# Four conditional layers on one core: tile 0 passes the front as two units of 256 tokens, its MLP begins with half-wide chunks, the bias columns come by small DMAs, and the loads are reordered

## The chip, the cores and the metric

The kernel runs on one core of a Trainium2 chip. Its time is the device time of one execution in microseconds (us). The kernel before takes 242.04 us, the median of three runs (241.72 to 242.17). The engines are called as the profile calls them: PE is the matrix engine and PEld its weight loads, DVE the vector engine, ACT the scalar engine, POOL the general one, SP the one that only issues DMAs. ACT and POOL issue DMAs too.

## What is computed

x is 2 batches of 1,024 tokens of width 256, in float32. Every batch has its own index into the weights of each layer.

```python
x = x + (x @ W0[subj].T + b0[subj])                       # layer 0
h = relu(x @ W1[lang] + b1[lang])                         # 256 -> 64, layer 1
s = x + (h @ W2[lang] + b2[lang])
x = x + layernorm(s) * gamma[lang] + beta[lang]
h = gelu(x @ fc1_w.T + fc1_b)                             # 256 -> 1024, layer 2
x = x + concat(h @ fc2_w.T + fc2_b, h @ experts_w[e].T + experts_b[e])
h = relu(x @ (wi + 2*low rank of subj).T)                 # 256 -> 1024, layer 3
x = x + h @ (wo + 2*low rank of subj).T
```

## The kernel before

**Arithmetic.** Nearly every product is made of three matmuls: each operand is split into a rounded high part (ACT copies it to fp32r) and a low part (DVE or POOL subtracts the high one), and `exact` (L640 to L644) adds high by high, high by low, low by high. So each operand costs a pass on ACT and one on DVE before PE can use it. Matmuls on float32 itself stand in the trace as two records each.

**Tiles and phases.** The 2,048 tokens are four tiles of 512. A tile passes a *front* (layers 0 and 1), then an MLP with the weights of layer 2, then one with those of layer 3. `PHASES` gives the order of the eight MLPs; each has 8 chunks of 128 hidden channels. A chunk is a round: `up` g makes 128 hidden channels of 512 tokens (6 matmuls of 128x512, 2 for the high part, 4 with a low part), ACT turns them into the high part and the whole (L990, L993; with GELU in layer 2), DVE makes the low part (`hid_lo`), and `down` g adds to `acc` (6 matmuls). `down` stands `LAG` = 2 rounds behind `up`.

**The front of a tile** is a chain of stages over engines. `x_in`: PE turns x, ACT and DVE make its high and low part. `w_fold`: PE multiplies layer 0's weights, with 1 added on the diagonal (`w_diag`), into layer 1's first weights, so that `l1a` can begin from x. `b0` and `b_fold`: PE turns the bias rows b0 and b1 into columns and folds them. `l1a`, `h1`, `h1_lo`: the 64 hidden channels, twice side by side. `l0`, `x1_copy`: layer 0's result, 24 matmuls of 128x256 a tile. `w_adapt`: ACT copies the second weights of layer 1 and a bias row, behind the sum of the rows b0 and b2 that POOL makes at L1199 (L923, L925), and POOL makes their low parts. `l1b`, `s`: second product and sum. `stats`, `centre`, `x2_tok`: layer norm on DVE, with a power on POOL. `ln_out`: PE turns the result; `x2_hi` (ACT, L950), `x2_lo` (DVE, L1105) and `x2` (ACT) are what the MLP reads. `up` of a phase's first chunk waits for `x2_lo`.

**Weights** come in pieces. `w_plain`: PE turns a piece into PSUM (8 transposes, but 4 for `w0`), `w_hi` (ACT, L910) and `w_lo` (DVE) split it. `fc2_0` alone is copied a second time by ACT (L917) so that POOL can make its low part. `fc1_0` serves chunks 0 to 3, `fc1_1` chunks 4 to 7; both halves of fc2 serve every `down`.

**What sets the order.** `make_plan` (L49) writes one list, `PLAN`, and every engine walks it and does its own part of each stage, in that order and with waits on semaphores. The list has a prologue written out by hand and then, for each round g, `up` g, `hid_lo` g-1, whatever `put(g, ...)` has set there, and `down` g-2. Each PSUM area is given to a stage of the list by `PROLOGUE_AREA` and `make_areas` and is free again when the stage before has been read. `KEEP_WARM` (L39) is how many matmuls on the identity PE does for nothing ahead of `ln_out` 0 and of `w_fold` 0. SP issues the loads of the start in an order of its own (from L567), ACT issues the first tile of x, layer 1's first weights and fc1_0.

## Time and profile before

| | |
|---|---|
| median of 3 runs | 242.04 us |
| the profiled execution | 241.84 us, its span 240.2 us |
| PE busy in the span | 230.4 us, 96% |
| DVE, ACT, POOL busy | 135.1, 112.2, 33.6 us |
| HBM read, written | 10.24 MB, 2.10 MB |

Times are from the span's start. A chain row gives the start of a piece, its length and what ran in it, back from the last instruction of the program. A timeline row gives start, length, engine, line, operation, destination and sources, how many records, and in brackets the idle time ahead of it with what ended it. "PEclk" is the clock that was granted to PE as a share of 2.4 GHz, so 0.50 is 1.2 GHz.

### The profile page before, as it was taken

The numbers are of one execution on the slowest core, as the hardware profiler recorded it, in microseconds if no ns is written. First come the engines' busy times: TensorE is split into PE (matmuls) and PEld (weight loads), VectorE is DVE, ScalarE is ACT, GpSimd is POOL, SyncE is SP. The second block draws the span as 40 slices with busy tenths as digits, with TensorE's granted clock in tenths as the row PEclk, the third lists the DMA queues.
The fourth block names the chain that finished last, engine by engine and source line by source line (L and its number), as shares of the span: only waits on it lengthen the run. The fifth ranks groups of instructions, "written<-read, shape, count | busy, mean of one in ns | idle before, by whom it ended". The sixth has DMA issues, their size and how long they took to land.

```text
span 240.2 us, 3173 instructions
## 1 busy us (share of the span) xinstructions
PE 230.4 (96%) x1116; PEld 190.3 (79%) x1116; DVE 135.1 (56%) x220; ACT 112.2 (47%) x180; POOL 33.6 (14%) x30
## 2 busy tenths in 40 slices
PE   7997999997999999999999999999999999999993
PEld 7896888875888888888888888888888888888881
DVE  1459458947677856953747719932744472234222
ACT  2477685486645763145466633145455351111211
POOL 4125000302003443100000000100033421000000
PEclk9999799999999999999999999999999999999999
DMA  5796573644576540000050000000320000005002
GB/s 139 200 300 88 73 110 108 110 69 65 86 122 81 76 97 0 0 0 3 0 87 0 0 4 1 0 0 0 58 32 0 0 3 0 0 0 80 10 0 87
DMA packets 60977, 12.55 MB, mean 52 GB/s; under 512 B 55946, under 2 KB 60386, under 8 KB 60962
## 3 DMA queue, kind: packets, MB, share of 16 engines
q1 hardware_dynamic: 59234, 11.16, 25.4%
q10 hardware_dynamic: 1600, 1.18, 1.7%
q8 instruction: 9, 0.15, 0.2%
q14 instruction: 6, 0.05, 0.1%
q0 software_dynamic: 128, 0.01, 0.0%
HBM read 10.24 MB, written 2.10 MB: 51 GB/s over the span
## 4 chain that ended last, share of the span: by engine, by line
PE 92%; ACT 3%; DVE 3%; issue 1%; POOL 0%; POOLq 0%; ACTq 0%
PE hid_ps L642 13%; PE hid_ps L644 12%; PE hid_ps L643 12%; PE acc L642 12%; PE acc L643 12%; PE acc L644 12%; PE pairs L647 4%; PE acc L651 1%; PE pairs L749 1%; PE pairs L750 1%; PE pairs L748 1%; PE pairs L651 1%; PE pairs L761 1%; PE pairs L731 1%; PE pairs L762 1%; PE pairs L726 1%
## 5 line engine op out<-in xcount | busy, mean ns | idle before, releaser
L995 ACT ACTIVATE hid_hi<-hid_ps 128x512 fp32r<-128x512 f32 x32 | 19.1, 597 | 57.9 <-PE hid_ps L644 57.9
L1141 DVE SCALAR_TENSOR_TENSOR hid_lo<-hid_ps,hid_hi 128x512 fp32r<-128x512 f32 x32 | 22.0, 687 | 31.0 <-ACT hid_hi L995 31.0
L990 ACT ACTIVATE hid_hi<-hid_ps,bias 128x512 fp32r<-128x512 f32 x32 | 22.0, 688 | 35.5 <-PE hid_ps L644 35.4
L642 PE MATMUL hid_ps<-res_hi,fc_hi 128*128 128x512 f32 x64 | 25.8, 404 | 3.5 <-DVE res_lo L1105 3.5
L1016 DVE TENSOR_TENSOR hid_lo<-hid,hid_hi 128x512 fp32r<-128x512 f32 x32 | 22.1, 690 | 12.4 <-ACT hid L993 12.3
L644 PE MATMUL hid_ps<-res_hi,fc_lo 128*128 128x512 f32 x64 | 25.8, 404 | 0.0
L643 PE MATMUL hid_ps<-res_lo,fc_hi 128*128 128x512 f32 x64 | 25.8, 402 | 0.0
L642 PE MATMUL acc<-hid_hi,fc_hi 128*128 128x512 f32 x64 | 25.7, 402 | 0.0
L642 PE MATMUL acc<-hid_hi,wo_hi 128*128 128x512 f32 x64 | 25.6, 400 | 0.0
L642 PE MATMUL hid_ps<-res_hi,wi_hi 128*128 128x512 f32 x64 | 25.4, 397 | 0.0
L643 PE MATMUL acc<-hid_lo,wo_hi 128*128 128x512 f32 x64 | 25.4, 396 | 0.0
L644 PE MATMUL hid_ps<-res_hi,wi_lo 128*128 128x512 f32 x64 | 25.4, 396 | 0.0
L644 PE MATMUL acc<-hid_hi,wo_lo 128*128 128x512 f32 x64 | 25.4, 396 | 0.0
L643 PE MATMUL hid_ps<-res_lo,wi_hi 128*128 128x512 f32 x64 | 25.3, 396 | 0.0
L643 PE MATMUL acc<-hid_lo,fc_hi 128*128 128x512 f32 x64 | 25.3, 396 | 0.0
L644 PE MATMUL acc<-hid_hi,fc_lo 128*128 128x512 f32 x64 | 25.3, 396 | 0.0
L993 ACT ACTIVATE hid<-hid_ps,bias 128x512 f32<-128x512 f32 x32 | 21.8, 682 | 0.0
L642 PEld LDWEIGHTS hid_ps<-res_hi,fc_hi 128*128 128x128 f32 x64 | 12.2, 191 | 7.0 <-issue 4.1
L1184 POOL TENSOR_TENSOR wi_lo<-merged,wi_hi 128x1024 fp32r<-128x1024 f32 x4 | 9.6, 2403 | 47.0 <-ACT wi_hi L979 47.0
L1191 POOL TENSOR_TENSOR rstd<-var_eps,mhalf 128x4 f32<-128x4 f32 x4 | 4.6, 1138 | 82.4 <-DVE var_eps L1084 82.4
L1132 DVE TENSOR_TENSOR merged<-pairs,raw 128x1024 f32<-128x1024 f32 x8 | 9.8, 1225 | 8.8 <-PE pairs L731 5.0
L644 PEld LDWEIGHTS hid_ps<-res_hi,fc_lo 128*128 128x128 f32 x64 | 12.3, 192 | 3.0
(149 smaller groups left out, 417.5 us busy)
## 6 DMA issues: line engine op xcount, KB each, us to landing
out_dram<-out_tok SPq DMA_DIRECT2D x24, 64.0 KB, 2.0
raw<-in_L_cond_fc_w_dram SPq DMA_DIRECT2D x2, 512.0 KB, 5.3
raw<-in_L_cond_wi_dram SPq DMA_DIRECT2D x16, 64.0 KB, 2.3
raw<-in_L_cond_wo_dram SPq DMA_DIRECT2D x32, 32.0 KB, 2.0
x_tok<-in_x_dram SPq DMA_DIRECT2D x16, 64.0 KB, 2.5
x_tok<-in_x_dram ACTq DMA_DIRECT2D x1, 512.0 KB, 3.5
raw<-in_L_cond_weight_dram SPq DMA_DIRECT2D x2, 256.0 KB, 2.9
raw<-in_L_cond_fc_w_dram ACTq DMA_DIRECT2D x1, 512.0 KB, 3.9
```

The costliest lines, as they stand in the source:

```text
L642: mm(dst, w_hi, a_hi, start=start, stop=False)
L643: mm(dst, w_hi, a_lo, start=False, stop=False)
L644: return mm(dst, w_lo, a_hi, start=False, stop=stop)
L647: return nc.tensor.transpose(dst, source, ident[0:source.shape[0], 0:source.shape[0]])
L651: mm(bank[:, 0:P], ident[:], ident[:], start=True, stop=True)
L990: fn(dst, hid_ps[:, arg % 2], ACT.Gelu, bias=bias_fc1(j)).then_inc(hid_hi_s, 1)
L993: fn(hid[:, n % 2], hid_ps[:, arg % 2], ACT.Gelu, bias=bias_fc1(j)).then_inc(hid_full, 1)
L995: fn(dst, hid_ps[:, arg % 2], ACT.Relu).then_inc(hid_hi_s, 1)
L1016: return v.tensor_tensor(lo, whole, hi.bitcast(F32), ALU.subtract)
L1132: v.tensor_tensor(merged[:, n % 2], source, raw[:, SLOT[(0, arg[1])]], ALU.add).then_inc(summed, 1)
L1141: v.scalar_tensor_tensor(out=hid_lo[:, s], in0=hid_ps[:, arg % 2], scalar=0.0, in1=hid_hi[:, s].bitcast(F32), op0=ALU.max, op1=ALU.subtrac ...
L1184: return g.tensor_tensor(lo, whole, hi.bitcast(F32), ALU.subtract)
```

## The change

**Units.** Tile 0 passes the front as two *units* of 256 tokens (`UNITS`), the others stay one unit each, so tile 1 is now unit 2, tile 2 unit 3 and tile 3 unit 4. Every stage of the front has a unit as its argument. PSUM is given out by banks of 512 instead of areas of 1,024 (`PROLOGUE_BANKS`).

**Rounds.** The chunks 0 to 3 of the first MLP are done for unit 0 (rounds 0 to 3), then for unit 1 (rounds 4 to 7), each 256 tokens wide; chunks 4 to 7 follow 512 wide (rounds 8 to 11), and all later rounds are numbered four higher than before. `EARLY_DOWNS` says which `down` stands in which of the first rounds. The three stages of the low-rank weights of batch 0 (`lora_a`, `lora_t`, `lora_b`) go from rounds 2, 2 and 6 to rounds 11, 12 and 13; tile 1's `x_in` goes from the prologue into round 4.

**Low part of fc1_0** in two steps: `w_lo` for chunks 0 and 1 before `x2_tok` 0, `w_lo2` for chunks 2 and 3 after `x2_lo` 0.

**Bias columns.** b0 and b1 are loaded as columns, one element to a partition, by three DMAs, instead of as rows that PE turns; stage `b0` is gone. **Fold** 64 wide: `w_fold` multiplies with the 64 columns once, and ACT and DVE write them twice. **Loads.** x of tile 0 in two DMAs; fc1_0 goes from ACT's queue to SP's, ahead of b1 and b2; layer 1's second weights (`adapt_loads`) go from SP to ACT; tile 1's x goes behind fc2_1 and fc1_1. **Keep-warm** matmuls: 4 ahead of `ln_out` 0, 1 ahead of `w_fold` 0, 4 more ahead of `up` 0.

```diff
-KEEP_WARM = 10, 3
+KEEP_WARM = 4, 1, 4
...
+TOKENS = 512
+
+
+UNITS = [(0, 0, 2), (0, 2, 4), (1, 0, 4), (2, 0, 4), (3, 0, 4)]
+HALF_UNITS = (0, 1)
...
+ROUNDS = [(0, j, t0, 256) for t0 in (0, 256) for j in range(CHUNKS // 2)]
+ROUNDS += [(0, j, 0, TOKENS) for j in range(CHUNKS // 2, CHUNKS)]
+ROUNDS += [(ph, j, 0, TOKENS) for ph in range(1, len(PHASES)) for j in range(CHUNKS)]
...
+PLACE = [sum(n // 256 for _, _, _, n in ROUNDS[:g]) for g in range(len(ROUNDS) + 1)]
+EARLY_DOWNS = {0: (), 1: (), 2: (), 3: (0, 1), 4: (2,), 5: (3,), 6: (), 7: (4,), 8: (5,), 9: (6, 7)}
+WI_WO_AT = (12, "wi_0"), (15, "wi_1"), (16, "wo_0"), (18, "wo_1")
...
-    plan = [("x_in", 0), ("w_diag", 0), ("x_in_lo", 0), ("w_fold", 0), ("w_plain", w0_), ("w_fold_lo", 0),
-            ("w_hi", w0_), ("w_lo", w0_), ("b0", 0), ("l1a", 0), ("b_fold", 0), ("w_adapt", 0), ("h1", 0),
-            ("h1_lo", 0), ("l0", 0), ("x1_copy", 0), ("l1b", 0), ("s", 0), ("bias", 0), ("w_plain", fc1_0), ("w_hi", fc1_0),
-            ("x_in", 1), ("w_plain", fc2_0), ("stats", 0), ("w_hi", fc2_0), ("centre", 0), ("x2_tok", 0), ("w_lo", fc1_0),
-            ("w_lo", fc2_0), ("ln_out", 0), ("x2_hi", 0), ("x2_lo", 0), ("x2", 0), ("x_in_lo", 1)]
+    plan = [("x_in", 0), ("x_in", 1), ("w_diag", 0), ("x_in_lo", 0), ("w_fold", 0), ("w_plain", w0_), ("w_fold_lo", 0),
+            ("w_hi", w0_), ("b_fold", 0), ("w_lo", w0_), ("x_in_lo", 1), ("w_adapt", 0), ("l1a", 0), ("h1", 0),
+            ("h1_lo", 0), ("l1a", 1), ("h1", 1), ("l0", 0), ("x1_copy", 0), ("h1_lo", 1), ("l1b", 0), ("s", 0),
+            ("w_plain", fc1_0), ("w_hi", fc1_0), ("w_plain", fc2_0), ("stats", 0), ("l0", 1), ("x1_copy", 1),
+            ("w_hi", fc2_0), ("l1b", 1), ("bias", 0), ("centre", 0), ("w_lo", fc1_0), ("x2_tok", 0), ("s", 1),
+            ("w_lo", fc2_0), ("ln_out", 0), ("x2_hi", 0), ("x2_lo", 0), ("w_lo2", fc1_0), ("stats", 1)]
...
-    for at, piece in ((0, fc2_1), (1, fc1_1)):
-        for name in ("w_plain", "w_hi", "w_lo"):
-            put(at, name, piece)
-    for at, name in ((1, "l1a"), (1, "h1"), (1, "h1_lo"), (2, "l0"), (2, "x1_copy"), (2, "l1b"), (2, "s"), (3, "stats"),
-                     (4, "centre"), (5, "x2_tok"), (6, "ln_out"), (6, "x2_hi"), (7, "x2_lo"), (7, "x2")):
-        put(at, name, 1)
+    for name in ("w_plain", "w_hi", "w_lo"):
+        put(0, name, fc2_1)
+    for at, name in ((1, "centre"), (2, "x2"), (2, "x2_tok"), (3, "ln_out"), (3, "x2_hi"), (3, "x2_lo"), (5, "x2")):
+        put(at, name, 0 if (at, name) == (2, "x2") else 1)
+    for name in ("w_plain", "w_hi"):
+        put(3, name, fc1_1)
+    put(4, "w_lo", fc1_1)
+    for at, name in ((4, "x_in"), (5, "x_in_lo"), (6, "l1a"), (6, "h1"), (6, "h1_lo"), (7, "l0"), (7, "x1_copy"), (7, "l1b"),
+                     (7, "s"), (8, "stats"), (8, "centre"), (9, "x2_tok"), (10, "ln_out"), (10, "x2_hi"), (10, "x2_lo"),
+                     (11, "x2")):
+        put(at, name, 2)
...
-    for batch, at in ((0, (2, 2, 6)), (1, (27, 28, 29))):
+    for batch, at in ((0, (11, 12, 13)), (1, (31, 32, 33))):
         for n, name in enumerate(("lora_a", "lora_t", "lora_b")):
             put(at[n], name, batch)
-    for at, name in ((8, "b0"), (8, "bias"), (6, "w_diag"), (7, "w_adapt"), (10, "w_fold"), (10, "w_fold_lo"), (10, "b_fold")):
+    for at, name in ((12, "bias"), (11, "w_diag"), (12, "w_adapt"), (14, "w_fold"), (14, "w_fold_lo"), (14, "b_fold")):
...
-            q.dma_start(b0_raw[0:K, b, :], as_rows(b0[bass.ds(subj, 1)])).then_inc(b0_loaded[b], 16)
+            q.dma_start(b_cols[:, b, 0:K], b0[bass.ds(subj, 1)].rearrange("a (k p) -> p (a k)", p=P),
+                        allow_slow_non_contiguous=True).then_inc(b0_loaded[b], 16)
...
-                q.dma_start(w1_raw[:, :, half * A:(half + 1) * A],
-                            w1[bass.ds(lang, 1)].rearrange("a (k p) n -> p (a k) n", p=P)).then_inc(fold_loaded[b][half], 16)
-
-        def b1_load(q, lang, b):
-
-            q.dma_start(b0_raw[K:K + 1, b, :].rearrange("r (h a) -> r h a", h=2),
-                        b1[bass.ds(lang, 1)].unsqueeze(1).to_broadcast([1, 2, A])).then_inc(b0_loaded[b], 16)
+                q.dma_start(b_cols[half * A:(half + 1) * A, b, K:K + 1],
+                            b1[bass.ds(lang, 1)].rearrange("a n -> n a"),
+                            allow_slow_non_contiguous=True).then_inc(b0_loaded[b], 16)
+
+        B_COLS_LOADS = 3
...
             load_piece(PIECE_NO[(0, "w0")])
             sp.wait_ge(rows_zero, 1)
             b0_loads(sp, subj[0], 0)
+            load_piece(PIECE_NO[(0, "fc1_0")])
             sp.wait_ge(lang_loaded, 16)
             lang = [sp.value_load(idx[0:1, B:B + 1], min_val=0, max_val=w1.shape[0] - 1)]
             b1_load(sp, lang[0], 0)
             b2_loads(sp, lang[0], 0)
-            adapt_loads(sp, lang[0], 0)
-            load_x(1)
             load_piece(PIECE_NO[(0, "fc2_0")])
             gamma_loads(sp, lang[0], 0)
             beta_loads(sp, lang[0], 0)
+            sp.wait_ge(exp_loaded, 16)
+            expert = [sp.value_load(idx[0:1, 2 * B:2 * B + 1], min_val=0, max_val=ex_w.shape[0] - 1)]
+            load_piece(PIECE_NO[(0, "fc2_1")])
             load_piece(PIECE_NO[(0, "fc1_1")])
+            load_x(last_unit(1))
             for b in range(1, B):
                 subj[b] = sp.value_load(idx[0:1, b:b + 1], min_val=0, max_val=w0.shape[0] - 1)
...
+                    pe.wait_ge(fold_loaded[arg], 16)
                     pe.wait_ge(diag_added, arg + 1)
                     for k in range(K):
                         for c in range(K):
-                            last = mm(dst[:, k * P:(k + 1) * P], slot[:, c * D + k * P:c * D + (k + 1) * P],
-                                      w1_raw[:, c, 0:A].unsqueeze(1).to_broadcast([P, 2, A]),
-                                      start=c == 0, stop=c == K - 1)
+                            last = mm(dst[:, k * A:(k + 1) * A], slot[:, c * D + k * P:c * D + (k + 1) * P], w1_raw[:, c],
+                                      start=(k, c) == (0, 0), stop=(k, c) == (K - 1, K - 1))
                     last.then_inc(pair_full, 1)
                 elif name == "b_fold":
-                    pe.wait_ge(fold_loaded[arg][0], 16)
-                    pe.wait_ge(fold_loaded[arg][1], 16)
-                    pe.wait_ge(b0_ready, arg + 1)
-                    for c in range(K):
-                        last = mm(dst[:, 0:1], w1_raw[:, c], bias_of(arg, "b0", c), start=c == 0, stop=c == K - 1)
+                    pe.wait_ge(fold_loaded[arg], 16)
+                    pe.wait_ge(b0_loaded[arg], 16 * B_COLS_LOADS)
+                    for half in range(2):
+                        for c in range(K):
+                            last = mm(dst[half * A:(half + 1) * A, 0:1], w1_raw[:, c], bias_of(arg, "b0", c),
+                                      start=c == 0, stop=c == K - 1)
                     last.then_inc(pair_full, 1)
                 elif name == "w_plain":
                     b, piece = arg
@@ -731,37 +794,40 @@
                             last = mm(dst[:, j * D:(j + 1) * D], la[:, f:f + P], lb[:, F:F + D], start=True, stop=True)
...
+                    if arg < 2:
+
+                        wait_released(pe, LAST_EARLY[4 + arg])
+
                     if arg == 0:
-
-                        wait_released(pe, LAST_EARLY[2])
-
+                        for _ in range(KEEP_WARM[2]):
+                            keep_busy(hid_ps[:, 0])
                     if arg >= 2 and arg - 2 in GELUS:
                         pe.wait_ge(hid_full, GELUS.index(arg - 2) + 1)
                     elif arg >= 2:
                         pe.wait_ge(hid_lo_s, arg - 1)
-                    if j % (CHUNKS // 2) == 0:
-
-                        half = j // (CHUNKS // 2)
-                        if layer == 2:
-                            wait_plain(pe, (0, f"fc1_{half}"))
-                        else:
-                            pe.wait_ge(merged_lo, MERGED.index((b, f"wi_{half}")) + 1)
+                    if layer == 2 and j == 0:
+                        pe.wait_ge(plain_lo, LOW_NO[("w_lo", (0, "fc1_0"))] + 1)
+                    elif layer == 2 and j in (CHUNKS // 4, CHUNKS // 2):
+                        wait_plain(pe, (0, f"fc1_{j // (CHUNKS // 2)}"))
+                    elif layer == 3 and j % (CHUNKS // 2) == 0:
+                        pe.wait_ge(merged_lo, MERGED.index((b, f"wi_{j // (CHUNKS // 2)}")) + 1)
                     w_hi, w_lo = (fc1_hi, fc1_lo) if layer == 2 else (wi_hi, wi_lo)
                     for k in range(K):
                         if j == 0 and layer == 2:
-                            pe.wait_ge(x2_lo, K * t + k + 1)
+                            u = t0 // 256 if ph == 0 else last_unit(t)
+                            pe.wait_ge(x2_lo, K * u + k + 1)
                         elif j == 0 and k == 0:
...
-            act.dma_start(x_tok[:, 0], x_rows[0:TOKENS, :].rearrange("(i p) d -> p i d", p=P)).then_inc(x_loaded[0], 16)
+            for u in HALF_UNITS:
+                first, end = UNITS[u][1:]
+                act.dma_start(x_tok[:, 0, first:end],
+                              x_rows[first * P:end * P, :].rearrange("(i p) d -> p i d", p=P)).then_inc(x_loaded[u], 16)
             act.wait_ge(mhalf_ready, 1)
             fn(table_warm[:], mhalf[:, 0:1], ACT.Gelu)
             act.wait_ge(lang_loaded, 16)
             lang = act.value_load(idx[0:1, B:B + 1], min_val=0, max_val=w1.shape[0] - 1)
             w1_loads(act, lang, 0)
-
-            fc1_first = raw[:, SLOT[(0, "fc1_0")]].rearrange("p (c h) -> p c h", c=CHUNKS // 2)
-            act.dma_start(fc1_first, fc1_w[0:HALF, :].rearrange("(c p) h -> p c h", p=P)).then_inc(raw_loaded[SLOT[(0, "fc1_0")]], 16)
+            adapt_loads(act, lang, 0)
...
+                elif name in ("w_lo", "w_lo2") and arg in BY_DVE:
                     dve.wait_ge(plain_hi, BY_DVE.index(arg) + 1)
                     hi, lo = plain_dest(arg[1])
-                    subtract_high(lo, shaped(source, arg[1]), hi).then_inc(plain_lo, 1)
+                    whole = shaped(pair(("w_plain", arg)), arg[1])
+                    if LOW_LAST[arg] > LOW_NO[("w_lo", arg)]:
+
+                        n = whole.shape[2] // 2
+                        part = slice(0, n) if name == "w_lo" else slice(n, 2 * n)
+                        hi, lo, whole = hi[:, :, part], lo[:, :, part], whole[:, :, part]
+                    subtract_high(lo, whole, hi).then_inc(plain_lo, 1)
                 elif name == "x_in_lo":
-                    s = arg % RES_SLOTS
```

The stages `x_in`, `l1a`, `h1`, `l0`, `x1_copy`, `l1b`, `s`, `stats`, `centre`, `x2_tok`, `ln_out`, `x2_hi`, `x2_lo` and `x2` get the bounds of their unit in place of those of a tile, and the hidden parts lie in a ring whose places are 256 wide.

In the order pieces the program's digits are left out of names (h_hi is h1_hi, fc_hi is fc1_hi or fc2_hi, w_hi any of the weights).

ACT, from the first copy of layer 0's result to the first GELU; before:

```order
L942 ACTIVATE x_tok<-acc 128x512 x2
L869 ACTIVATE bias<-hid_ps 128x12
L873 ACTIVATE bias<-hid_ps,bias 128x1 x2
L910 ACTIVATE fc_hi<-pairs 128x2x512
L887 ACTIVATE res_hi<-acc 128x512 x2
L910 ACTIVATE fc_hi<-hid_ps 128x8x128
L917 ACTIVATE merged<-hid_ps 128x1024
L950 ACTIVATE res_hi<-pairs,bias 128x512 x2
L959 ACTIVATE res<-pairs,bias 128x512 x2
L990 ACTIVATE hid_hi<-hid_ps,bias 128x512
```

The same place now:

```order
L1019 ACTIVATE x_tok<-pairs 128x512
L986 ACTIVATE fc_hi<-acc 128x2x512
L1019 ACTIVATE x_tok<-pairs 128x512
L986 ACTIVATE fc_hi<-hid_ps 128x8x128
L993 ACTIVATE merged<-hid_ps 128x1024
L940 ACTIVATE bias<-pairs 128x12
L944 ACTIVATE bias<-pairs,b_cols 128x1 x2
L1028 ACTIVATE res_hi<-pairs,bias 128x256 x2
L1070 ACTIVATE hid_hi<-hid_ps,bias 128x256
L1073 ACTIVATE hid<-hid_ps,bias 128x256
L986 ACTIVATE fc_hi<-pairs 128x8x128
```

Tile 1's high part (L887) has left this place, `x2` (L959) comes later, and behind the second unit's copy (the second L1019) stand both copies of fc2_0 (L986, L993) and three for the biases, ahead of the first unit's `x2_hi` (L1028).

PE, from the keep-warm matmuls ahead of the first `ln_out`; before:

```order
L651 MATMUL pairs<-ident 128x128 x10
L647 MATMUL pairs<-ident,x_tok 128x128 x8
L642 MATMUL hid_ps<-res_hi,fc_hi 128x512
L643 MATMUL hid_ps<-res_lo,fc_hi 128x512
L644 MATMUL hid_ps<-res_hi,fc_lo 128x512
L642 MATMUL hid_ps<-res_hi,fc_hi 128x512
L643 MATMUL hid_ps<-res_lo,fc_hi 128x512
L644 MATMUL hid_ps<-res_hi,fc_lo 128x512
L647 MATMUL pairs<-ident,raw 128x128 x8
```

PE now, from `up` 3 (its six matmuls) to the first of `down` 0:

```order
L706 MATMUL hid_ps<-res_hi,fc_hi 128x256
L707 MATMUL hid_ps<-res_lo,fc_hi 128x256
L708 MATMUL hid_ps<-res_hi,fc_lo 128x256
L706 MATMUL hid_ps<-res_hi,fc_hi 128x256
L707 MATMUL hid_ps<-res_lo,fc_hi 128x256
L708 MATMUL hid_ps<-res_hi,fc_lo 128x256
L711 MATMUL pairs<-ident,x_tok 128x128 x4
L711 MATMUL pairs<-ident,raw 128x128 x8
L706 MATMUL acc<-hid_hi,fc_hi 128x256
L707 MATMUL acc<-hid_lo,fc_hi 128x256
```

Between `up` 3 and `down` 0 stand the second unit's `ln_out` (L711 from x_tok) and the transposes of fc1_1.

SP, from the load of the bias b0; before:

```order
L445 DMA b_raw<-in_L_cond_bias_dram 2x128
L446 DMA row_raw<-in_L_cond_bias_dram 2x256
L576 TENSOR_LOAD idx
L576 ISA x2
L456 ISA
L456 DMA b_raw<-in_L_cond_b_dram 1x2x64
L461 ISA
L461 DMA row_raw<-in_L_cond_b_dram 2x256
L489 ISA
L489 DMA w_rows<-in_L_cond_W_dram 64x2x256
```

SP now:

```order
L505 DMA b_cols<-in_L_cond_bias_dram 128x2x1
L507 DMA row_raw<-in_L_cond_bias_dram 2x256
L599 DMA raw<-in_L_cond_fc_w_dram 128x4x256
L641 TENSOR_LOAD idx
L641 ISA x2
L516 ISA
L516 DMA b_cols<-in_L_cond_b_dram 64x1 x2
L524 ISA
L524 DMA row_raw<-in_L_cond_b_dram 2x256
L602 DMA raw<-in_L_cond_fc_w_dram 128x1024
```

Ahead of b1 (L516) and b2 (L524) stands the 512 KB load of fc1_0 (L599), and b1 is two DMAs.

## Rows read from the trace of the kernel before

**Rows 1.** The page: PE's busy time, and a DMA's time to landing.

```profile
PE 230.4 (96%) x1116; PEld 190.3 (79%) x1116; DVE 135.1 (56%) x220; ACT 112.2 (47%) x180; POOL 33.6 (14%) x30
...
raw<-in_L_cond_fc_w_dram SPq DMA_DIRECT2D x2, 512.0 KB, 5.3
```

**Rows 2.** Stretches: length, busy of PE, PEld, DVE, ACT, POOL, PEclk, DMA.

```profile
24.20:24.40 0.20, 0.20 (x2) 0.15 (x2) 0.20 (x1) 0.20 (x1) 0.20 (x1) 1.00 0.70 71
24.40:24.60 0.20, 0.20 (x2) 0.20 (x1) 0.20 (x2) 0.20 (x2) 0.05 (x1) 0.56 0.36 55
...
27.80:28.00 0.20, 0.20 (x4) 0.20 (x3) 0.00 (x0) 0.12 (x1) 0.00 (x0) 0.91 0.32 31
...
50.00:57.00 7.00, 5.10 (x23) 3.71 (x21) 4.67 (x7) 5.00 (x8) 0.00 (x0) 1.00 0.44 67
```

**Rows 3.** Chain (start, length, what) up to the first `up`; its PE timeline row.

```profile
18.05 0.87 PE hid_ps L647 x8
...
22.42 0.70 ACT res_hi L950
23.14 0.76 DVE res_lo L1105
...
24.04 0.47 PE L642 MATMUL hid_ps<-res_hi,fc_hi 128*128 128x512 f32 x1 [1.61 <-DVE res_lo L1105]
```

**Rows 4.** The chain ahead of the second MLP, and PE's timeline row there.

```profile
49.85 1.14 ACT res_hi L950 x2
50.99 1.28 ACT lb L969
52.30 1.48 DVE lb L1118
...
...
55.65 0.47 PE L642 MATMUL hid_ps<-res_hi,fc_hi 128*128 128x512 f32 x1 [1.90 <-DVE res_lo L1105]
```

**Rows 5.** The chain again: a matmul 512 wide and one 256 wide.

```profile
32.43 0.24 PE hid_ps L643
...
88.14 0.12 PE pairs L749
```

**Rows 6.** Timelines of ACT, SP, PEld and POOL: DMA issues and their waiters.

```profile
5.61 0.49 ACTq L858 DMA_DIRECT2D raw<-in_L_cond_fc_w_dram  x1
...
6.05 0.69 SPq L456 DMA_DIRECT2D b_raw<-in_L_cond_b_dram  x1
6.94 0.52 SPq L461 DMA_DIRECT2D row_raw<-in_L_cond_b_dram  x1
...
9.54 0.13 PEld L647 LDWEIGHTS pairs<-ident,b_raw 3*128 3x128 f32 x1 [0.70 <-DMA b_raw<-in_L_cond_b_dram]
...
9.94 0.74 POOL L1199 TENSOR_TENSOR w_rows<-row_raw 64x256 f32<-64x256 f32 x1 [3.76 <-DMA row_raw<-in_L_cond_b_dram]
```

**Rows 7.** ACT's timeline in the prologue, and one row of PE's.

```profile
11.20 0.50 PE L701 MATMUL pairs<-bias,w_raw 128*128 128x1 f32 x4
...
13.85 0.58 ACT L942 ACTIVATE x_tok<-acc 128x512 f32<-128x512 f32 x1
16.26 0.41 ACT L873 ACTIVATE bias<-hid_ps,bias 128x1 f32<-128x1 f32 x2
19.09 1.04 ACT L910 ACTIVATE fc_hi<-hid_ps 128x1024 fp32r<-128x1024 f32 x1
19.99 1.06 ACT L917 ACTIVATE merged<-hid_ps 128x1024 f32<-128x1024 f32 x1
```

**Rows 8.** DVE's timeline: `x2_tok` of a tile, a low part 1,024 wide, one `hid_lo`.

```profile
20.27 1.67 DVE L1098 SCALAR_TENSOR_TENSOR x_tok<-x_tok,rstd 128x256 f32<-128x256 f32 x4
29.24 1.23 DVE L1016 TENSOR_TENSOR fc_lo<-pairs,fc_hi 128x1024 fp32r<-128x1024 f32 x1 [3.50 <-ACT fc_hi L910]
30.39 0.68 DVE L1016 TENSOR_TENSOR hid_lo<-hid,hid_hi 128x512 fp32r<-128x512 f32 x1
```

**Rows 9.** The tile view of the raw weights: DMA time to landing.

```profile
DMA to landing us min/median/max: 2.0/2.4/5.5
```

431 lines of the change are left out of this document (241 added, 190 removed).

## The prediction

> **What bounds the kernel now.** I read the page first: PE is busy for 230.4 of 240.2 us [rows 1], so nothing but work taken off PE, or idle or slow time of PE, can move the end. The table of stretches and the chain of waits then say where PE does not run at full rate. There are four places. First, the front of tile 0: the MLP's first matmul stands at 24.04, behind transposes, ACT's `x2_hi` at 22.42 and DVE's `x2_lo` at 23.14 [rows 3]. Second, right behind it the granted clock falls: full until 24.4, and full again only from about 27.8, where the slice to 28.0 reads 0.91 [rows 2]. That stretch of 3.4 us at the 1.2 GHz level does the work of half of it, so it costs 1.7. PE had been idle for 1.61 us before [rows 3]. Third, the second MLP begins at 55.65 after a wait of 1.90: ACT made `x2_hi` at 49.85, but DVE's `x2_lo` stood behind the low-rank piece lb, which ACT copied at 50.99 and DVE finished at 52.30 + 1.48 [rows 4]. There the clock stayed full [rows 2]. Fourth the tail, which nothing here touches. From 55.65 to the last `down` PE does not wait.
>
> So I count everything to one mark: the first `up` of the second MLP, 55.65 before. What is behind the mark is the same work in the same order, four round numbers later; it moves as one block. The new `w_fold` of batch 1 is narrower and its `b_fold` has two matmuls more, both under 0.2 us, against one transpose less: nothing.
>
> **The front.** Small loads set its start. Before, b1 was issued at 6.05 and PE had it at 9.54, 3.5 later; b2 was issued at 6.94 and POOL had it at 9.94, 3.0 later [rows 6]. Now SP issues fc1_0 ahead of them (0.49 by ACT's row) and b1 twice (0.69 each) [rows 6]: the second b1 goes out at 6.05 + 0.5 + 0.75 = 7.3, b2 at 8.2. At unchanged landing times PE gets b1 at 10.8 and POOL gets b2 at 11.2. `b_fold` stands ahead of `l1a` in PE's order, so PE begins `l1a` at about 11.2 (four records of `b_fold` took 0.50 [rows 7]).
>
> From there PE is the path: 2 x 6 matmuls of `l1a` and 12 of `l0`, 0.12 each [rows 5], are 2.9; `l1b` of unit 0 is 4 x 0.12 = 0.5; the transposes of fc1_0 and of fc2_0 are 0.87 each [rows 3]; `l0` of unit 1 is 1.45: 11.2 + 6.6 = 17.8. POOL's sum of b0 and b2 ends at 11.2 + 0.74 = 11.95 [rows 6], and the copies and low parts behind it finish about when `l0` does, so they don't add. Then ACT is the path, since it has to take the pieces in the list's order: copy of unit 1's layer 0 0.6, fc2_0 high 1.0, fc2_0 whole 1.05, the biases 0.5 [rows 7], first half-wide `x2_hi` 0.35 (half of 0.70 [rows 3]): 3.6 with a hand-over, so 21.4. DVE adds 0.45 for the half-wide `x2_lo`. The first `up` is then at 21.9, 2.1 before 24.04. The layer norm of unit 0 does not count: DVE's `x2_tok` of two blocks takes 0.82 (half of 1.67 [rows 8]) and is done near 18.7, long before ACT comes to `x2_hi`. Splitting `w_lo` and x's DMA, the 64-wide fold and w2's move to ACT's queue are hidden in the same way, below b1's landing. If fc1_0 did not delay the small loads and they took the 2.0 that is the least of the raw pieces [rows 9], the front would gain up to 1.5 more; if they took 5.5, the most there, it would lose 2.0 to 2.5 of its gain. I take the unchanged ones, since they are rows of these very loads.
>
> The Trainium skill has rules against this part. "DMA: Bandwidth & Descriptors", section "Queues, rings and completion order", says that each DMA engine consumes the descriptors of one issuing queue in order and takes turns between queues, so fc1_0 on SP's queue stands in front of b1 and b2, where on ACT's it only took turns with them. By the rule they would be later than I count; that is the third rival below.
>
> **The first rounds.** Four half-wide `up`s (6 x 0.12 = 0.72 each) come before any `down`. What follows them on PE is unit 1's `ln_out`, and PE cannot pass it. Its path from the first `up` at 21.9: `up` 0 to 22.7; ACT's two GELUs of half width 0.7, to 23.4; fc2_1's high part 1.04 on ACT [rows 7], to 24.5; on DVE its low part 1.23, then `hid_lo`, `centre`, `hid_lo`, `x2_tok` (0.35, 0.82, 0.35, 0.82; halves of the rows [rows 8]) to 28.1; the last two transposes of `ln_out`, 0.25, and fc1_1's 0.87, to 29.2. In these 7.3 us PE has 4 x 0.72 + 0.87 + 0.44 + 0.87 = 5.1 of work. It idles 2.2, most of it in one piece ahead of `ln_out` 1. One more wait follows: tile 1's `x_in` needs the bank of fc1_1 and so its low part, which ACT and DVE finish about 0.25 after PE gets there.
>
> Is there another late comer behind? Unit 2's `x2_lo` comes in round 10 and the three low-rank stages only from round 11, so the 1.90 goes. I followed DVE through rounds 7 to 11: `stats`, `centre` and `x2_tok` of unit 2 end within 0.2 us of the moment at which PE wants `ln_out`, and `x2_lo` ends some 2 us before `up` 12. In rounds 11 to 14 DVE has 2.2 to 3.8 us of work a round against 2.8 to 3.7 of PE, and a `down` has two rounds of slack. So it holds, with the low parts of lb and la 1.48 each [rows 4]; with that cover gone a late `hid_lo` would cost what it is late, up to 1.5.
>
> **The sum, to the mark.** Front -2.1. The slow clock, if it does not come again, -1.7. The wait for `x2_lo` of tile 1 -1.9. New waits +2.2 and +0.25. Work that stood ahead of the first `up` and is now behind it: x_in of tile 1, 8 transposes, +0.87, and unit 1's half of `ln_out` +0.44. Halving: 48 matmuls of 512 become 96 of 256, and 2 x 0.12 against 0.235 makes +0.25. In all -1.7. The profiled execution took 241.84 us, 1.6 more than its span; so 240.1, and the median of the runs shown is 0.2 above it: **240.3**. Own bounds of this case: the small loads between 1.5 better and 0.8 worse, and my waits are each good to 0.5: 239.0 to 241.2.
>
> **Rivals.**
> *The clock falls once more.* Before, 1.6 us of idle PE was followed by 3.4 us at half clock, and the 1.90 at the second MLP was not [rows 2 to 4]. The new idle piece of nearly 2 us lies where PE had little dense work before it, like the first. For it: the resemblance. Against: the second case, and eight keep-warm matmuls before `up` 0. A fall before 26 would mostly be hidden in the idle time; one after 28 costs 1.7 in full: 242.0, no difference.
> *The new wait is smaller than counted, or the small loads land early.* If ACT and DVE hand over as tightly as PE's own stream, and b1 lands 2.0 after issue, 1.4 more are gained: 238.9.
> *The small loads queue behind fc1_0.* Place: SP's queue between 5 and 13 us. A 512 KB load there lands 5.3 us after issue [rows 1]: fc1_0, issued near 4.9, at 10.2. If b1 and b2 only then start and still take 3.0, PE has b1 at 13.2 and not 10.8, and all behind moves by 2.4: 242.7, slower. The mechanism decides the sign from a lateness of 2.2 on (242.5); below 1.2 it is still faster.
> *The change does not do what it says.* The MLP starts early, but only with `up`s; the steady stream starts with `down` 0 near 29.2. That is in the sum already, as the 2.2; were the gap at the second MLP not removed as well (if unit 2's `x2_lo` were late again), the whole would be 242.2.
>
> **How the numbers follow.** Forecast 0.50; clock falls 0.25; tighter 0.08; queueing 0.11; the gap at the second MLP stays 0.06. A measurement of this kernel tells 0.2% (0.48 us) from no change, so faster is below 241.56 and slower above 242.52. The forecast is faster in 19 of 20 (0.47), the clock case, spread by the same bounds around 242.0, in 3 of 10 (0.08), the tighter one always (0.08), queueing seldom (0.01): 0.64. Same: 0.02 + 0.11 + 0.01 + 0.03 = 0.17. Slower: 0.01 + 0.06 + 0.09 + 0.03 = 0.19. The range reaches from the tighter case to the clock case and the near side of queueing: 238.8 to 242.4.
>
> **What would show it.** In the changed kernel's profile: the first half-wide `up` at 21.9, give or take 0.8; ACT, not DVE, ahead of it; PE's `b_fold` waiting for the DMA of b1 until near 10.8; an idle piece of PE of nearly 2 us ahead of unit 1's `ln_out`, and `down` 0 near 29; no wait at the second MLP's first `up`, which stands near 53.9; PEclk full from 24 to 32. Wrong would be: PEclk 0.50 behind 27, b1 or b2 later than 11.5, or a PE wait longer than 0.5 between 31 and 60.

## The result, and the profile after

The changed kernel takes 245.81 us (median of four runs, 245.38 to 246.18); the kernel before took 242.06 beside it (241.72 to 242.17). The ratio is 1.016, interval 1.013 to 1.018: slower by 3.8 us, where 240.3 was predicted. The ratios here and below leave out executions more than 1.5% above the fastest of their kernel (247.57 in experiment 1, 244.41 in experiment 2), while medians and ranges include them.

| | before | after |
|---|---|---|
| profiled execution, own time | 241.84 | 246.18 |
| span | 240.2 | 244.2 |
| first `up` | 24.04 | 22.79 |
| the mark: first `up` of the second MLP | 55.65 | 56.47 |
| last `down` matmul begins | 234.61 | 238.67 |
| from the mark to it | 178.96 | 182.20 |

The table splits the 4.34 us between the profiled executions: 0.82 at the mark, 3.24 behind it, and 0.28 behind the last `down` and around the span (own time less the rounded span: 1.98 against 1.64).

First the stretches of the kernel after, to be read as [rows 2]. The column that matters is PEclk, third from the end.

```profile
11.60:11.80 0.20, 0.20 (x4) 0.20 (x4) 0.00 (x0) 0.20 (x1) 0.20 (x1) 0.94 1.05 251
11.80:12.00 0.20, 0.20 (x4) 0.20 (x3) 0.00 (x0) 0.20 (x2) 0.20 (x1) 0.50 0.94 169
15.20:15.40 0.20, 0.20 (x3) 0.20 (x3) 0.00 (x0) 0.20 (x1) 0.00 (x0) 1.00 1.07 343
...
28.80:29.00 0.20, 0.06 (x1) 0.09 (x2) 0.20 (x1) 0.20 (x2) 0.00 (x0) 0.61 1.06 107
32.20:32.40 0.20, 0.20 (x3) 0.20 (x3) 0.00 (x0) 0.20 (x1) 0.00 (x0) 0.86 0.68 110
```

The stretch at half clock behind the first `up` [rows 2] did go, and two others came: from 11.8 to 15.2, inside the narrow matmuls of layers 0 and 1, and from 28.9 to about 32.3. Each stands in or behind a PE wait that the trace shown of the kernel before does not have at that length: PE idled 0.46 ahead of the transpose of the bias rows there, and `ln_out` of tile 1 did not wait. (The variants of that kernel in experiments 3 and 9 have 1.54 at the first place, and no fall behind it.) Here are PE's rows with those waits, from its timeline:

```profile
10.17 0.41 PE L763 MATMUL hid_ps<-b_cols,w_raw 128*64 128x1 f32 x8 [1.49 <-DMA b_cols<-in_L_cond_b_dram]
...
22.79 0.36 PE L706 MATMUL hid_ps<-res_hi,fc_hi 128*128 128x256 f32 x1 [0.33 <-DVE res_lo L1205]
26.46 0.39 PE L706 MATMUL hid_ps<-res_hi,fc_hi 128*128 128x256 f32 x1 [0.41 <-ACT hid L1073]
28.94 1.09 PE L711 MATMUL pairs<-ident,x_tok 128*128 128x128 f32 x4 [1.51 <-DVE x_tok L1197]
...
67.70 0.47 PE L706 MATMUL acc<-hid_hi,fc_hi 128*128 128x512 f32 x1 [1.99 <-DVE res L1255]
```

The wait of 1.90 at the second MLP [rows 4] is gone: its first `up` at 56.47 has no bracket. The last row is what replaced it. It is the first `down` of the second MLP, and it needs the accumulator that DVE empties with `res` (acc plus bias plus residual) of the first MLP. DVE's timeline ahead of it:

```profile
58.87 1.48 DVE L1096 TENSOR_TENSOR la<-la_raw,la 32x1280 fp32r<-32x1280 f32 x1 [3.40 <-ACT la L1045]
...
62.49 1.47 DVE L1215 STREAM_TRANSPOSE lb_raw<-lb_raw 96x1280 f32<-96x1280 f32 x1
63.88 0.65 DVE L1096 TENSOR_TENSOR hid_lo<-hid,hid_hi 128x512 fp32r<-128x512 f32 x1
65.29 1.48 DVE L1219 SCALAR_TENSOR_TENSOR lb<-lb_raw,lb 32x1280 fp32r<-32x1280 f32 x1 [0.77 <-ACT lb L1048]
66.81 1.41 DVE L1255 SCALAR_TENSOR_TENSOR res<-acc,bias,res 128x512 f32<-128x512 f32 x2
```

The same `res` in the kernel before:

```profile
61.31 1.41 DVE L1155 SCALAR_TENSOR_TENSOR res<-acc,bias,res 128x512 f32<-128x512 f32 x2 [1.93 <-PE acc L644]
```

The reader is to see two things. DVE idles 3.40 us until ACT has copied `la`, and from 58.87 on it has no rest until `lb`; so its load over rounds 11 to 14 is not too high on the whole, it is late and in the wrong order. And `lb`, which nothing needs before round 15, stands ahead of `res`, which PE needs at once. `res` starts 10.3 us behind the mark; before it started 5.7 behind it, and DVE had idled 1.93 us until PE had filled the accumulator.

### The profile page after: what moved, and what is told of

Read it like the earlier page. It is cut to its first block, busy times and chain, and to the rows that moved or that the text cites. A ratio compares the mean times of both kernels' runs of the same rounds, so it can differ in the third digit from the quotient of the medians.

```text
span 244.2 us, 3314 instructions
## 1 busy us (share of the span) xinstructions
PE 230.6 (94%) x1168; PEld 192.5 (79%) x1168; DVE 136.6 (56%) x229; ACT 114.0 (47%) x192; POOL 35.0 (14%) x31
## 4 chain that ended last, share of the span: by engine, by line
PE 84%; DVE 5%; ACT 4%; issue 2%; DMA 2%; SPq 2%; ACTq 0%
PE acc L706 11%; PE acc L707 11%; PE acc L708 11%; PE hid_ps L706 11%; PE hid_ps L708 11%; PE hid_ps L707 11%; PE pairs L711 4%; PE pairs L815 2%; PE pairs L816 2%; PE pairs L814 2%; DMA b_cols<-in_L_cond_b_dram 1%; PE pairs L789 1%; PE pairs L706 1%; PE pairs L794 1%; PE pairs L828 1%
## 5 line engine op out<-in xcount | busy, mean ns | idle before, releaser
L1070 ACT ACTIVATE hid_hi<-hid_ps,bias 128x512 fp32r<-128x512 f32 (+1 forms) x36 | 23.1, 641 | 33.9 <-PE hid_ps L708 33.9
L1096 DVE TENSOR_TENSOR hid_lo<-hid,hid_hi 128x512 fp32r<-128x512 f32 (+1 forms) x36 | 22.7, 631 | 12.6 <-ACT hid L1073 12.5
L706 PE MATMUL acc<-hid_hi,fc_hi 128*128 128x512 f32 (+1 forms) x72 | 27.5, 382 | 2.3 <-DVE res L1255 2.0
L706 PE MATMUL hid_ps<-res_hi,fc_hi 128*128 128x512 f32 (+1 forms) x72 | 26.9, 374 | 0.7 <-ACT hid L1073 0.4
L708 PE MATMUL acc<-hid_hi,fc_lo 128*128 128x512 f32 (+1 forms) x72 | 26.8, 372 | 0.0
L707 PE MATMUL acc<-hid_lo,fc_hi 128*128 128x512 f32 (+1 forms) x72 | 26.8, 372 | 0.0
L708 PE MATMUL hid_ps<-res_hi,fc_lo 128*128 128x512 f32 (+1 forms) x72 | 26.7, 371 | 0.0
L707 PE MATMUL hid_ps<-res_lo,fc_hi 128*128 128x512 f32 (+1 forms) x72 | 26.7, 371 | 0.0
L1073 ACT ACTIVATE hid<-hid_ps,bias 128x512 f32<-128x512 f32 (+1 forms) x36 | 22.9, 636 | 0.5 <-DVE hid_lo L1096 0.5
L706 PEld LDWEIGHTS acc<-hid_hi,fc_hi 128*128 128x128 f32 x72 | 13.9, 192 | 5.0 <-issue 2.0
```

Of the source, the lines that this page charges most:

```text
L706: mm(dst, w_hi, a_hi, start=start, stop=False)
L707: mm(dst, w_hi, a_lo, start=False, stop=False)
L708: return mm(dst, w_lo, a_hi, start=False, stop=stop)
L1070: fn(dst, source, ACT.Gelu, bias=bias_fc1(j)).then_inc(hid_hi_s, 1)
L1073: fn(hid[:, n % 2, 0:width], source, ACT.Gelu, bias=bias_fc1(j)).then_inc(hid_full, 1)
L1096: return v.tensor_tensor(lo, whole, hi.bitcast(F32), ALU.subtract)
```

## The experiments

They ran later, in three groups on three chips (experiments 2 to 5; 1, 6 and the first kernel of 9; 7, 8 and the last kernel of 9), each with the kernel before beside it. The kernel before gave 48 times in all, and they fall into three sets by the mean granted clock of the execution: 23 at 0.996 or more, median 240.39 (240.14 to 240.98); 17 at 0.989 to 0.992, median 241.85; 8 at 0.983, median 243.03. So a ratio mixes two things, and I compare the traces stretch by stretch and name the clock. "Tail" is from the mark to the start of the last `down` matmul. The columns from "span" on are those of the one profiled execution.

| kernel | median | span | clock | first `up` | mark | tail |
|---|---|---|---|---|---|---|
| before (shown above) | 242.06 | 240.2 | 0.991 | 24.04 | 55.65 | 178.96 |
| after (shown above) | 245.81 | 244.2 | 0.985 | 22.79 | 56.47 | 182.20 |
| after, again | 244.83 | 241.7 | 1.000 | 21.52 | 53.97 | 182.19 |
| after, stages (5, 5, 12) | 241.22 | 242.4 | 0.978 | 24.19 | 58.02 | 178.84 |
| after, warm ahead of b_fold | 244.38 | 243.1 | 0.989 | 22.11 | 54.56 | 182.95 |
| after, warm ahead of ln_out 1 | 246.97 | 245.1 | 0.979 | 24.11 | 56.57 | 182.91 |
| after, stages (5, 5, 12), warm ahead of b_fold | 241.25 | 239.6 | 0.991 | 21.33 | 55.15 | 178.84 |
| after, stages (5, 5, 12), warm ahead of b_fold and ln_out 1 | 240.41 | 238.8 | 1.000 | 21.78 | 54.42 | 178.84 |
| after, stages (11, 12, 14), warm ahead of b_fold and ln_out 1 | 244.98 | 243.2 | 0.992 | 21.51 | 53.95 | 183.64 |
| after, stages (5, 5, 13), warm ahead of b_fold and ln_out 1 | 242.34 | 240.1 | 1.000 | 21.37 | 54.00 | 180.55 |
| after, stages (5, 5, 12), warm ahead of b_fold and ln_out 1, small loads first | 240.20 | 238.2 | 1.000 | 21.16 | 53.79 | 178.84 |
| before, stages (7, 8, 9) | 243.09 | 240.7 | 0.993 | 23.94 | 52.15 | 183.00 |
| before, stages (2, 2, 8) | 238.43 | 236.8 | 1.000 | 24.14 | 52.35 | 178.89 |

**1. The changed kernel once more**

> The changed kernel itself, once more, beside its variants. Theory: its loss of 3.2 us behind the second MLP's first up is work order and comes every time, while the granted clock may fall or stay in the front; so 243.5 to 246.5, and in the trace again a PE wait of about 2.0 for res near 66. Rival (the loss was a state of one chip): within 1 us of the kernel before.

Measured 244.83 (243.68 to 247.57), ratio 1.020 (1.012 to 1.028), the profiled execution 243.68. It had the same program and the same waits, and no stretch at half clock at all. Two rows of its PE timeline, the first `up` and the wait for `res`:

```profile
21.52 0.35 PE L706 MATMUL hid_ps<-res_hi,fc_hi 128*128 128x256 f32 x1 [0.33 <-DVE res_lo L1205]
...
65.19 0.47 PE L706 MATMUL acc<-hid_hi,fc_hi 128*128 128x512 f32 x1 [1.99 <-DVE res L1255]
```

And one stretch of it, from the mark on:

```profile
54.00:70.00 16.00, 13.23 (x65) 10.01 (x64) 12.08 (x14) 10.78 (x21) 2.02 (x2) 1.00 0.57 89
```

The tail is 182.19, as in the first profile (182.20): the loss behind the mark came again. The mark is at 53.97 and not 56.47: the two stretches at half clock cost 2.5 us there. So the loss is not a state of one chip; the kernels of experiments 4 and 5 have the same wait of 1.99 on another chip.

**2. The low-rank stages early**

```diff
-    for batch, at in ((0, (11, 12, 13)), (1, (31, 32, 33))):
+    for batch, at in ((0, (5, 5, 12)), (1, (31, 32, 33))):
```

> The changed kernel, with the three low-rank stages of batch 0 in rounds 5, 5 and 12 in place of 11, 12 and 13. Theory A (their new place is what makes the kernel slow: DVE turns lb_raw, ACT then copies lb, DVE finishes lb, and only then does DVE come to res, which PE's down 12 waits for) expects no PE wait over 0.3 us between 60 and 72, that is 2.0 + 0.3 + 0.5 us and the half us of issue around them gone, about 3 us off: 242.6 to 243.2. Rival (DVE is simply full in rounds 11 to 16, so the same work costs it anywhere near): a wait as long comes elsewhere and the time stays within 1 us of 245.8.

Measured 241.22 (240.17 to 244.41), ratio 1.000 (0.993 to 1.007). Its tail is 178.84, against the 178.96 of before: all that was lost behind the mark (3.36 from 182.20) came back. The three later kernels with stages (5, 5, 12) have the same 178.84. The time came below the 242.6 to 243.2 that I expected, since that range was built on the 245.8 of executions at a clock of 0.985 to 0.992, and two of these four had 0.996 and 0.997. Two of PE's longest waits (in total, times, longest), and then the same stretch as above:

```profile
PE pairs L711 <- DVE x_tok L1197: 1.5, 1, 1.5
PE hid_ps L763 <- DMA b_cols<-in_L_cond_b_dram: 1.2, 1, 1.2
```

```profile
54.00:70.00 16.00, 16.00 (x79) 12.83 (x79) 11.41 (x16) 11.39 (x23) 2.46 (x2) 1.00 0.55 87
```

No wait for `res` is left, and PE is busy in all 16.00 us (in this trace the mark is at 58.02, so the first `down` of the second MLP lies near 69, inside the stretch). The profiled execution was still 244.41, for its front had two longer stretches at half clock (9.8 to 16.7 and 30.3 to 33.7), which put its mark at 58.02.

**3. The same in the kernel before, late**

```diff
-    for batch, at in ((0, (2, 2, 6)), (1, (27, 28, 29))):
+    for batch, at in ((0, (7, 8, 9)), (1, (27, 28, 29))):
```

> The kernel before, with only the three low-rank stages of batch 0 moved, from rounds 2, 2 and 6 to 7, 8 and 9, the same place ahead of the second MLP's res as in the changed kernel. Theory A expects the wait of 1.9 us ahead of the second MLP gone and a new one of about 3 us in its place behind it: 242.1 + 3.2 - 1.9 = 243.4. If the new place is harmless: 240.2.

Measured 243.09 (241.85 to 244.01), ratio 1.009 (1.003 to 1.015). The wait of 1.90 at the mark went and another for `res` came behind it, of 1.94 where I had expected about 3, as PE's timeline has it:

```profile
57.23 0.50 PE L642 MATMUL acc<-hid_hi,fc_hi 128*128 128x512 f32 x1 [0.30 <-DVE hid_lo L1016]
...
63.47 0.77 PE L642 MATMUL acc<-hid_hi,fc_hi 128*128 128x512 f32 x1 [1.94 <-DVE res L1155]
```

There the clock fell in the wait (PEclk 0.50 from 63.3 to 66.7), which the 183.00 of the tail holds as well. Its one execution at clock 1.000 took 241.85, 1.5 above the kernel before at full clock (240.39): about 3.3 lost behind the mark and 1.9 won at it. So the loss belongs to the place of the three stages and not to units, halves or loads.

**4. Keep-warm matmuls in the front**

```diff
-KEEP_WARM = 4, 1, 4
+KEEP_WARM = 4, 4, 4
...
                 elif name == "b_fold":
+                    if arg == 0:
+                        for n in range(6):
+                            keep_busy(dst)
```

> The changed kernel, with PE busy on identity matmuls while it waits for layer 1's first weights and for the bias columns (4 in place of 1 ahead of w_fold, 6 more ahead of b_fold). Theory B (the clock fell at 11.8 because PE stood idle from 8.7 to 10.2) expects PEclk full from 5 to 16, 15 matmuls 256 wide at 0.12 and not 0.213 us, so the first up at 21.3 in place of 22.8 and about 1.4 us off the whole: 244.4. Rival (the front's end is set by ACT and by loads): the clock is mended and the first up stays at 22.5 or later, 245.5 or more.

Measured 244.38 (243.52 to 245.01), ratio 1.014 (1.009 to 1.020). In its profile no stretch ahead of 67 is below full clock, and the mark is at 54.56, 1.9 earlier than in the first profile of after. The first `up` was at 22.11 and not at the 21.3 expected, since b1 landed later in this execution (`b_fold` at 11.00). But the clock fell at 67.2, 1.4 us behind the wait for `res`, and stayed at 0.50 until near 70.6.

**5. Keep-warm matmuls ahead of unit 1's ln_out**

```diff
                 elif name == "ln_out":
+                    if arg == 1:
+                        for n in range(6):
+                            keep_busy(dst)
```

> The changed kernel, with 6 identity matmuls ahead of unit 1's ln_out, in the 1.5 us in which PE waits there. Theory C (the clock fell at 28.9 because of that wait, and its slow stretch to 32.3 delays everything behind) expects PEclk full from 28 to 34, down 0 at 29.8 in place of 31.4, 1.5 to 1.7 us off: 244.2. Rival (what follows is paced by ACT and DVE, whose low part of fc1_1 comes at 34): less than 0.5 us off.

Measured 246.97 (244.95 to 247.04), ratio 1.023 (1.017 to 1.030): not what was expected. The clock did stay full around 30, as expected, but the profile has the front at half clock from 9.9 to 16.7 and again from 67.9 to 71.3, behind the wait for `res`. With one hole filled the time depends on the others as before; this run by itself says nothing on the price of a fall.

**6. Both remedies, then a third**

The edits of 2 and 4 together, and then those of 5 with them.

> The changed kernel with both remedies: low-rank stages in rounds 5, 5, 12 and the keep-warm matmuls ahead of w_fold and b_fold. Theory (the two losses are independent and add): the front as in the run with keep-warm matmuls (second MLP at 54.6 and no stretch at half clock before 28), the rest as in the run with the early stages (178.8 from there to the last matmul): span 239.0, time 240.6 profiled if no stretch falls behind 28, and 242.1 if one does; below the run with early stages alone by 1 to 3 us in the profile. Rival (the clock falls somewhere in any case, a fall prevented comes back later): no better than the run with the early stages alone, 241.2 median.

> As the one before, with 6 keep-warm matmuls in the wait ahead of unit 1's ln_out too. Theory: that wait of 1.5 us is the last idle piece ahead of a stretch at half clock, so PEclk reads full from 4 to 80 and the time is 240.2 to 240.6 in every round, spread under 0.4. Rival (the matmuls stand in the path, 0.6 us more than the wait holds): 0.3 to 0.8 slower than the kernel without them.

Measured with two 241.25 (240.12 to 241.92), ratio 0.999 (0.996 to 1.003). By its median this is what the rival forecast, no better than the early stages alone (241.22). Five of ten executions had a mean clock of 0.999 or 1.000 and took 240.12 to 241.00, the other five 0.991 to 0.993 and took 241.49 to 241.92. Its profile shows where the others lose: half clock from 27.2, inside this wait of PE, until 30.6.

```profile
27.48 1.09 PE L711 MATMUL pairs<-ident,x_tok 128*128 128x128 f32 x4 [1.51 <-DVE x_tok L1200]
```

```profile
27.40:27.60 0.20, 0.12 (x1) 0.15 (x2) 0.20 (x1) 0.20 (x2) 0.00 (x0) 0.50 0.67 61
...
30.60:30.80 0.20, 0.20 (x4) 0.20 (x4) 0.00 (x0) 0.20 (x1) 0.00 (x0) 0.96 1.16 181
```

Measured with all three 240.41 (240.18 to 240.95), ratio 0.997 (0.994 to 1.000), all ten executions at 0.996 or more. The two losses are independent: the early stages take the wait for `res` away (tail 178.84 in all of these), the matmuls in the waits take the falls away. Of the 30 executions of the three kernels with the waits ahead of `b_fold` and `ln_out` 1 filled and no PE wait above 0.91 behind the mark (here, (5, 5, 13) in 7, and 8) none is below 0.996, where five of ten were with `ln_out` 1 unfilled. So the rival, by which a fall comes back later, is out. Against the kernel before at full clock (240.39) it gains nothing.

**7. Which of the three stages**

Base: the kernel of 6 with all three remedies, with (11, 12, 14) and with (5, 5, 13) in place of (5, 5, 12).

> The changed kernel with keep-warm matmuls at three places, and of the low-rank stages of batch 0 only lora_b moved, from round 13 to round 14, so that DVE's low part of lb stands behind the first MLP's res (rounds 11, 12, 14). Theory A (that one piece of 1.48 us, with ACT's copy of lb ahead of it, makes the wait of 2.0 for res): no PE wait for res near 66, the stretch from the second MLP's first up to the last matmul shrinks from 182.2 to 179.5 to 180.7, the low parts of w_lora in round 15 may come up to 0.5 late; time 241.0 to 242.3. Rival B (la and the transpose of lb_raw are already too much for rounds 11 to 13): a wait of at least 1 us stays, 181.2 or more.

> The same base with lora_a and lora_t early (round 5) and lora_b alone in round 13 as the change has it (5, 5, 13). Theory A (lb's low part right ahead of res is itself the price, 1.48 less the slack of about 1): a PE wait of 0.4 to 1.5 for res, 179.3 to 180.4 from the second MLP's first up to the last matmul. Rival B (it is the queue of three stages in a row, lb being late only because its transpose is): no wait, 178.8 and a time within 0.3 of the kernel with (5, 5, 12), 240.4.

(11, 12, 14) measured 244.98 (244.16 to 245.14), ratio 1.012 (1.004 to 1.020). The wait for `res` is gone as expected, but the tail is 183.64 and not 179.5 to 180.7, for I had sized the other side wrong. ACT reached its copy of `lb` only at 65.47, behind `res_hi` and a GELU, DVE's low part followed at 66.77, and round 15's `w_lora` waited for it, not 0.5 but 2.57. The clock fell in that wait, at 68.5, and the tail holds that too:

```profile
65.47 1.26 ACT L1054 ACTIVATE lb<-lb_raw 96x1280 fp32r<-96x1280 f32 x1
...
66.77 1.48 DVE L1225 SCALAR_TENSOR_TENSOR lb<-lb_raw,lb 32x1280 fp32r<-32x1280 f32 x1 [1.08 <-ACT lb L1054]
...
68.76 1.22 PE L792 MATMUL pairs<-lb,la 96*128 96x512 f32 x2 [2.57 <-DVE w_lo L1102]
```

(5, 5, 13) measured 242.34 (242.06 to 242.75), ratio 1.004 (1.000 to 1.007), its tail is 234.55 - 54.00 = 180.55. PE's two waits:

```profile
63.61 0.47 PE L706 MATMUL acc<-hid_hi,fc_hi 128*128 128x512 f32 x1 [0.91 <-DVE res L1261]
67.15 0.72 PE L792 MATMUL pairs<-lb,la 96*128 96x512 f32 x2 [0.52 <-DVE w_lo L1102]
```

The tail goes 178.84 (5, 5, 12), 180.55 (5, 5, 13), 182.19 (11, 12, 13). So `lora_b` in round 13, right ahead of `res`, costs 1.7, and the other two stages, which push `lb` back further, 1.6 more. Theory A was right on the wait (0.91, in its 0.4 to 1.5) and just short on the tail (180.4 at most); but `lb` alone is only half of the loss.

**8. Small loads ahead of fc1_0**

```diff
-            load_piece(PIECE_NO[(0, "fc1_0")])
             ...
             b2_loads(sp, lang[0], 0)
+            load_piece(PIECE_NO[(0, "fc1_0")])
```

> The changed kernel with stages (5, 5, 12) and keep-warm matmuls at three places, and on SP's queue b1 and b2 ahead of fc1_0. Theory A (fc1_0 delays them only by its issue, 0.4 of SP's time): b_fold 0.4 to 0.6 earlier, first up 0.3 to 0.6 earlier, time 239.8 to 240.2 beside 240.4. Rival B (by the rule of the Trainium skill, DMA: Bandwidth & Descriptors, section Queues, rings and completion order, a load waits behind the descriptors that its queue holds already: they gain the transfer of 512 KB too): b1 lands below 2.8 us after its issue, where it took 3.4 to 3.5 behind fc1_0, and PE starts l1a 1 us or more earlier. Rival C (POOL's or ACT's steps set the front anyway): first up unchanged within 0.15.

Base: the kernel of 6 with all three remedies. Measured 240.20 (239.92 to 240.61), ratio 0.994 (0.990 to 0.998), beside 242.34 for (5, 5, 13) on the same chip and 240.41 for the base on another. The landing of b1's two loads in the DMA view of each, the base first, then this kernel:

```profile
b_cols<-in_L_cond_b_dram SPq DMA_DIRECT2D x2, 0.2 KB, 3.5
```

```profile
b_cols<-in_L_cond_b_dram SPq DMA_DIRECT2D x2, 0.2 KB, 2.5
```

With 512 KB ahead of them on the same queue the small loads took 1.0 us more from issue to landing (3.1 to 3.8 in the nine profiles with that order, against 2.5 here). That is in the direction of the rule that the prediction cites from the Trainium skill, "DMA: Bandwidth & Descriptors", section "Queues, rings and completion order". These rows do not single the queue out, though: in the new order fc1_0 is not under way at all when b1 is loaded, and in the kernel before, where fc1_0 went by ACT's queue, PE had b1 3.5 after issue as well [rows 6]. In any case the price is about 1.0 and not the whole transfer.

The first `up` stood at 21.16, where the profiles with fc1_0 in front and no fall ahead of it had 21.33 to 22.11. So Rival B had the landing right (below 2.8), but its 1 us for PE did not come. The time of 240.20 is within Theory A's range, but 0.2 below a base measured on another chip is not a gain that is shown. Nor does this run show how early PE could have begun, for it was busy with keep-warm matmuls right up to `b_fold`, as its timeline has it:

```profile
8.62 1.50 PE L715 MATMUL hid_ps<-ident 128*128 128x128 f32 x12
10.06 0.41 PE L766 MATMUL hid_ps<-b_cols,w_raw 128*64 128x1 f32 x8
```

**9. A version that beats both**

```diff
-    for batch, at in ((0, (2, 2, 6)), (1, (27, 28, 29))):
+    for batch, at in ((0, (2, 2, 8)), (1, (27, 28, 29))):
```

> The kernel before with one stage moved: lora_b of batch 0 from round 6 to round 8, behind x2_lo of tile 1 (lora_a and lora_t stay in round 2). Theory: DVE's low part of lb (1.48) no longer stands ahead of x2_lo, so the 1.90 us wait at the second MLP goes; behind the mark lora_b is one 1.5 us piece alone, not three stages and bias in a row, and hid_lo has the slack to take it: 238.2 to 238.8 where the kernel before has 240.2. Rival (any low-rank piece behind the first up of the second MLP makes a late hid_lo or res): a new wait of 1 us or more near 58 to 66, and a time of 239.8 or above.

Measured 238.43 (238.06 to 239.38), ratio 0.989 (0.986 to 0.992). It is the kernel before with one number changed. One of its seven executions ran at a mean clock of 0.989 (239.38); the six at 0.997 or more have a median of 238.30, 2.1 below the 240.39 of before at full clock. Waits of PE (in total, times, longest), and the stretch from 54 on, where before waited until 55.65 [rows 4]:

```profile
PE hid_ps L642 <- DVE res_lo L1105: 1.6, 1, 1.6
PE pairs L647 <- DMA b_raw<-in_L_cond_b_dram: 1.5, 1, 1.5
PE pairs L642 <- DVE fc_lo L1016: 0.4, 1, 0.4
```

```profile
54.00:70.00 16.00, 16.00 (x79) 13.19 (x79) 11.34 (x14) 10.72 (x21) 1.65 (x3) 1.00 0.51 80
```

The mark is at 52.35 with no wait, and nothing comes behind it: `lb` starts at 56.50 and ends before `hid_lo` at 58.01, and `res` follows at 58.62 in time. One last run put five keep-warm matmuls into the wait of 1.6 at the first `up` as well:

> The kernel before with lora_b in round 8 and five keep-warm matmuls in PE's wait of 1.6 us ahead of the first up. Theory: that wait is the only idle piece left that can be followed by a stretch at half clock; it did not come in seven executions of the kernel with lora_b in round 8, so the time is the same 238.1 to 238.5 with a smaller spread. Rival: the five matmuls reach past the wait and cost up to 0.5.

Measured 238.50 (238.16 to 238.59), ratio 0.986 (0.978 to 0.993): the same time as without them at full clock, within 0.2. The recorded expectation says that the clock had not fallen in the seven executions without them, but the one of 239.38 had a mean clock of 0.989; four executions are too few to tell whether the matmuls change that.

## Why the prediction was wrong

My sum gave 240.1 (241.84 - 1.7) for the profiled execution; it took 246.18. The 6.0 us between them are 3.2 behind the mark, 2.5 of half clock ahead of it, and 0.3 behind the last `down` and around the span; the rest to the mark came out at 0.0, but only because its misses cancel, as shown below.

**The step that failed first: "it moves as one block", with "so it holds".** Behind the mark the tail grew from 178.96 to 182.20. I had compared DVE's work in rounds 11 to 14 with PE's (2.2 to 3.8 against 2.8 to 3.7 us a round) and found room. The sum of the work was not the question. `la` could not start before ACT had copied it (3.40 us of idle DVE), `lb` hung on a transpose, a copy on ACT and a hand-over in turn, and it stood in the list ahead of `res`. I named the slack of a `down` and the lateness of `hid_lo` ("up to 1.5"), but not the one consumer without slack, the first `down` of the next MLP, which waits for `res`. Experiments 2, 3 and 7 settle this from both sides. I even named `lb` as the cause of the 1.90 [rows 4]; the change moved the same work from one boundary of the MLP to the next.

**The slow clock, -1.7.** The stretch that I took off did go, but I treated the rest of the front as safe. The rival "the clock falls once more" had 0.25; it came twice, once in the hole that I named and once behind b_fold's wait, which I had forecast as a wait but not as a place for a fall. The two cost 56.47 - 53.97 = 2.5. That a fall before 26 "would mostly be hidden in the idle time" was wrong too: the one at 11.8 moved the first `up` by 1.5. The deeper fault is the reference: half clock behind the first `up` is not part of the kernel before but of some executions. 23 of 48 had a mean clock of 0.996 or more, and the experiments' variants of it at full clock reach a mark of 52.15 and 52.35, so with its wait of 1.90 it would stand at 54.0 to 54.3, and the fall costs it about 1.5 net. A gain that the kernel already has in about half of its executions is not a gain of the change. All executions shown of before were near 242, and a single trace could not tell me.

**The front, -2.1.** At full clock -2.5 (24.04 to 21.52), measured without a fall. PE had b1 at 10.17 (10.43 in the second run) and not at 10.8, so the small loads were better than I took them. ACT's and DVE's half-wide steps ended the wait, as worked out; PE idled 0.33 ahead of DVE's low part. In the profiled execution half clock took about 1.5 of it back (22.79 - 21.52, and b_fold had begun 0.26 sooner).

**New waits, +2.2 and +0.25.** Right as a total and not in its parts. From the first `up` to the mark PE idled 2.47 in the second run of after: 1.50 ahead of `ln_out` 1, where I had expected nearly 2, then 0.43 for a GELU and 0.30 that I had not named, and 0.24 for fc1_1. The kernel with (2, 2, 8) idles 0.38 there, which the slow stretch of before had hidden, so the change adds 2.1.

**Moved work, +1.31.** 1.1 net: x_tok's 12 more transposes 1.43, less 0.3 by which its neighbours took less.

**Halving, +0.25.** Mis-sized: 96 matmuls of 256 took 12.39 against 48 x 0.2365 = 11.35, so +1.04. Their width is not the cause. 87 of them follow each other at 0.12 as I had counted; the extra 1.1 stands at nine places, where a stream begins behind other work or a wait (0.20 to 0.23) and where one ends ahead of a wait (0.28). Rows of the second run at such a place:

```profile
24.37 0.28 PE L707 MATMUL hid_ps<-res_lo,fc_hi 128*128 128x256 f32 x1
24.48 0.28 PE L708 MATMUL hid_ps<-res_hi,fc_lo 128*128 128x256 f32 x1
25.19 0.39 PE L706 MATMUL hid_ps<-res_hi,fc_hi 128*128 128x256 f32 x1 [0.43 <-ACT hid L1073]
25.42 0.28 PE L707 MATMUL hid_ps<-res_lo,fc_hi 128*128 128x256 f32 x1
```

**The wait for x2_lo of tile 1, -1.9.** Right at the mark; it came back behind it as 1.99.

So at full clock the mark came where it was forecast (53.97 for 53.95), but by luck: the front was 0.4 better than its term, the clock 0.2 worse, the waits 0.4 and the moved work 0.2 better, and the halving 0.8 worse, and these cancel. Against the kernel before at full clock the change is worth about 0.1 to 0.3 there. With the low-rank stages mended as well (241.25, 240.41, 240.20) it stays behind the one-number version (238.43): its mark is 53.8 to 54.4 against 52.35. Two units reach the MLP 2.6 us sooner and give 4.2 back: 2.1 of waits, 1.1 of moved work, 1.0 of breaks in the stream of the first rounds.

The rivals: queueing behind fc1_0 did not decide the sign, b1 came early; the gap at the mark did not stay; a tighter front than counted was true by 0.4 and hidden. None held the wait for `res`, and neither did my signs of being wrong, which looked for a long wait only up to 60 us.

What stays open: why a given wait is followed by half clock in one execution and not in the next. With the waits filled no fall came; what decides between two executions of one program the experiments do not show. Nor does a fall have one price: the groups of the kernel before lie 1.2 to 1.5 us apart, and a fall behind the wait for `res` added 0.7 to 0.8 to the tail (182.91 and 182.95 against 182.19). The 0.3 us more around the span, in every kernel with the changed front (1.87 to 2.01 against 1.62 to 1.74), has not been traced either.

## What to carry to other kernels

When work is moved to relieve one deadline, list by name the consumer at every boundary that it now passes and the instruction right behind it on its engine; a comparison of busy time by round does not see a late link in front of a consumer without slack. Before a stretch at half clock is counted as a gain, find out from repeated executions whether the kernel before always has it. And try the smallest edit first: moving one stage by two rounds gave about 2 us, while the large change won 0.1 to 0.3 at the mark and lost 3.2 behind it.

## What the runs showed of the hardware

The granted clock went to 0.50 in PE waits of 1.1 to 2.6 us or up to 1.6 us behind them, and came back after about 3.4 us, in two traces only after 6.8, in the front as behind it; the same waits in another execution of the same program (the second run of after, with 1.52, 1.5 and 1.99) were followed by no fall. With five or six keep-warm matmuls in such a wait it stayed at 1.00 there in every profile that had them (eight kernels).

The kernel before, on the three chips of the experiments, shows steps in the time that go with the mean granted clock: 240.39, 241.85 and 243.03 at about 0.998, 0.991 and 0.983. So this kernel has several times, 1.2 to 1.5 us apart, and its median depends on how often each comes.

Two loads of 0.2 KB, issued behind one of 512 KB on the same queue, landed 3.1 to 3.8 us after issue (nine profiles), and 2.5 us when issued ahead of it (one profile).

Matmuls of 128x256 in an unbroken stream at full clock began 0.12 us apart, half of the 0.2365 of 128x512 ones; the last one ahead of a wait took 0.28.
